# Row sums of the small products moved from GpSimd to VectorE, and pairs 2, 3 and the odd pairs reordered

## The edit

y_sums_1 and y_sums_2 are issued by VectorE instead of GpSimd, at the places shown. n4_quarters, one block of eight operations in pair 3, becomes single operations between others (n4_quarter, n4_sum), and the clearing of p2_b comes behind them. Pair 2 splits the left operands of products 5 and 6 later, and their order in MADE2 is changed. In the odd pairs two low-rank products of TensorE stand before product(4) and no longer in its middle, and on VectorE and ScalarE some operations around Z11 change places. The load of pair 4 has one more wait.

```diff
--- before.py
+++ after.py
@@ -50,7 +50,7 @@
 
 
     MADE1 = (0, 1, 2, None, 3, 4, 5)
-    MADE2 = (0, 1, 2, None, 3, 5, 4)
+    MADE2 = (0, 1, 2, None, 3, 4, 5)
     MADE3 = (1, 2, 0, None, 4, 5, 3)
     MADE4 = (1, 2, 0, None, 3, 4, None)
 
@@ -392,6 +392,7 @@
                 if loads_x and slot == 1 and first:
 
                     sp.wait_ge(y_lo_ready, at_y(2, 0))
+                    sp.wait_ge(x_lo_ready, at_pair(p + 1))
                     sp.wait_ge(xa_done, p + 1)
                     load_x(p + 2, 1)
 
@@ -781,17 +782,13 @@
                 pe.wait_ge(b_sel_loaded[1], 64 * (p + 1))
                 low_rank(a_ps[1], 1, 0)
 
-                def middle():
-                    final_z21(p)
-
-                    pe.wait_ge(z21_ready, p - 3)
-                    pe.wait_ge(b_sel_loaded[0], 64 * (p + 1))
-                    low_rank(c_ps, 0, 0, opens=True).then_inc(lr11_done, 1)
-
-                    pe.wait_ge(m5_ready, p + 1)
-                    low_rank(b_ps, 0, 1).then_inc(lr12_done, 1)
-
-                product(4, p, 0, middle)
+                pe.wait_ge(z21_ready, p - 3)
+                pe.wait_ge(b_sel_loaded[0], 64 * (p + 1))
+                low_rank(c_ps, 0, 0, opens=True).then_inc(lr11_done, 1)
+
+                pe.wait_ge(m5_ready, p + 1)
+                low_rank(b_ps, 0, 1).then_inc(lr12_done, 1)
+                product(4, p, 0, lambda: final_z21(p))
                 product(5, p, 0, lambda: final_z11(p))
                 pe.wait_ge(z_sum_ready, 3 * p + 2)
                 low_rank(a_ps[1], 1, 1).then_inc(lr1_done, 1)
@@ -1066,7 +1063,6 @@
                 y_high(S2_, i, 0)
                 take_m1(p, bank)
                 x_high(4, p, 1, i)
-                x_high(6, p, 1, i)
                 take_m5(p)
                 x_high(5, p, 1, i)
                 wc_high(p)
@@ -1075,6 +1071,7 @@
                 y_high(S4_, i, 0)
                 y_high(S3_, i, 0)
                 y_high(A22_, i, 0)
+                x_high(6, p, 1, i)
                 x_high(2, p + 1, 0, i + 1)
                 x_high(0, p + 1, 0, i + 1)
                 z_high(p, Z11, bank)
@@ -1153,8 +1150,8 @@
                 keep_p4(i, 1)
                 if not last:
                     x_high(2, p + 1, 1, i + 1)
+                z_high(p, Z11, bank)
                 wc_high(p)
-                z_high(p, Z11, bank)
                 if not last:
                     x_high(0, p + 1, 1, i + 1)
                 z_high(p, Z22, bank)
@@ -1220,6 +1217,31 @@
                 hi, lo = y_parts(n)
                 dve.wait_ge(y_hi_ready, at_y(i, g) + n)
                 nc.vector.tensor_tensor(lo, y_raw(n, g), hi.bitcast(F32), ALU.subtract).then_inc(y_lo_ready, 1)
+
+            def y_sums_1(i, g):
+
+                a11, a12, a21, a22 = y_blocks(g)
+                if g == 0:
+                    dve.wait_ge(x_loaded[1], 16 * i)
+                    dve.wait_ge(x_loaded[0], 16 * (i + 1))
+                if isinstance(i, int) and i == 1:
+
+                    dve.wait_ge(small_lo_ready, 2)
+                    dve.wait_ge(small_sum_ready, 3)
+                else:
+
+                    dve.wait_ge(y_lo_ready, at_y(i, g) - 1)
+                nc.vector.tensor_tensor(y_raw(S1_, g), a21, a22, ALU.add).then_inc(y_sum_ready, 1)
+                dve.wait_ge(y_sum_ready, at_four(i, g) + 1)
+                nc.vector.tensor_tensor(y_raw(S2_, g), y_raw(S1_, g), a11, ALU.subtract).then_inc(y_sum_ready, 1)
+
+            def y_sums_2(i, g):
+
+                a11, a12, a21, a22 = y_blocks(g)
+                dve.wait_ge(y_sum_ready, at_four(i, g) + 2)
+                dve.wait_ge(y_lo_ready, at_y(i, g) + S2_)
+                nc.vector.tensor_tensor(y_raw(S4_, g), a12, y_raw(S2_, g), ALU.subtract).then_inc(y_sum_ready, 1)
+                nc.vector.tensor_tensor(y_raw(S3_, g), a11, a21, ALU.subtract).then_inc(y_sum_ready, 1)
 
             def small_low(n):
                 raw, parts = SMALL_RIGHT[n]
@@ -1281,18 +1303,20 @@
                 nc.vector.tensor_tensor(z_parts[1][:, 1, :], src, z_parts[1][:, 0, :].bitcast(F32), ALU.subtract
                                         ).then_inc(z_lo_ready, 1)
 
-            def n4_quarters():
-
-
+            def n4_quarter(n):
+
+                dst, (r, c) = ((T1__, (0, 0)), (T3__, (0, 1)), (T2__, (1, 1)), (N4__, (1, 0)))[n]
+                hi, lo = parts_of(6, r, c)
                 dve.wait_ge(small_lo_ready, 4)
                 dve.wait_ge(prod_done, 12)
-                for dst, (r, c) in ((T1__, (0, 0)), (T3__, (0, 1)), (T2__, (1, 1)), (N4__, (1, 0))):
-                    hi, lo = parts_of(6, r, c)
-                    nc.vector.tensor_tensor(dst, hi.bitcast(F32), lo.bitcast(F32), ALU.add).then_inc(n4_sums, 1)
-                for n, (dst, first, second) in enumerate(((T1__, T3__, T1__), (T3__, T2__, T3__), (T2__, T2__, T1__),
-                                                          (N4__, N4__, T2__))):
-                    dve.wait_ge(n4_sums, 4 + n)
-                    nc.vector.tensor_tensor(dst, first, second, ALU.subtract).then_inc(n4_sums, 1)
+                nc.vector.tensor_tensor(dst, hi.bitcast(F32), lo.bitcast(F32), ALU.add).then_inc(n4_sums, 1)
+
+            def n4_sum(n):
+
+
+                dst, first, second = ((T1__, T3__, T1__), (T3__, T2__, T3__), (T2__, T2__, T1__), (N4__, N4__, T2__))[n]
+                dve.wait_ge(n4_sums, 4 + n)
+                nc.vector.tensor_tensor(dst, first, second, ALU.subtract).then_inc(n4_sums, 1)
 
             def z_sum(p, c, bank, first=False, i=None):
                 if c == Z11:
@@ -1457,21 +1481,23 @@
                 z_low(p - 1, Z21, a_ps[1])
                 small_low(2)
                 small_low(3)
+                y_sums_1(i, 0)
                 xa_low(p, 0)
                 y_low(A12_, i, 0)
                 y_low(S1_, i, 0)
                 y_low(S2_, i, 0)
+                y_sums_2(i, 0)
                 left_sum(4, p, 1)
                 left_sum(5, p, 1)
                 x_low(4, p, 1)
-                x_low(6, p, 1)
                 out_copy(p - 1, Z12)
-                x_low(5, p, 1)
                 add_p1_p6(i, 0)
                 add_p6(i, 0)
                 y_low(S4_, i, 0)
                 y_low(S3_, i, 0)
                 y_low(A22_, i, 0)
+                x_low(5, p, 1)
+                x_low(6, p, 1)
                 out_copy(p - 1, Z21)
                 x_low(2, p + 1, 0)
                 x_low(0, p + 1, 0)
@@ -1492,29 +1518,38 @@
                 out_copy(p - 1, Z12)
                 x_low(4, p, 0)
                 xa_low(p, 1)
+                n4_quarter(0)
+                n4_quarter(1)
                 x_low(5, p, 0)
+                n4_quarter(2)
+                n4_quarter(3)
                 out_copy(p - 1, Z21)
-                dve.wait_ge(m1_ready, p + 1)
-                nc.vector.memset(p2_b[:, :], 0.0).then_inc(p2_cleared, 1)
-                n4_quarters()
                 z_sum(p, Z11, bank)
                 x_low(2, p + 1, 1)
                 z_low(p, Z11, bank)
+                n4_sum(0)
                 x_low(0, p + 1, 1)
                 z_sum(p, Z22, bank)
+                n4_sum(1)
                 z_low(p, Z22, bank)
                 x_low(1, p + 1, 1)
                 z_sum(p, Z12, bank)
+                n4_sum(2)
                 z_low(p, Z12, bank)
+                n4_sum(3)
+                dve.wait_ge(m1_ready, p + 1)
+                nc.vector.memset(p2_b[:, :], 0.0).then_inc(p2_cleared, 1)
                 for n in range(4, 8):
                     small_low(n)
 
             def even_pair(p, i):
                 bank = a_ps[0]
+                y_sums_1(i, 0)
                 y_low(A12_, i, 0)
                 sum_z21_odd(p, i)
                 y_low(S1_, i, 0)
                 y_low(S2_, i, 0)
+                y_sums_2(i, 0)
                 z21_low(p - 1, p2_b[:, :])
                 out_copy(p - 1, Z12)
                 x_low(4, p, 1)
@@ -1526,6 +1561,7 @@
                 add_p6(i, 0)
                 out_copy(p - 1, Z21)
                 x_low(5, p, 1)
+                y_sums_1(i, 1)
                 x_low(2, p + 1, 0)
                 z_sum(p, Z11, bank, i=i)
                 z_low(p, Z11, bank)
@@ -1533,6 +1569,7 @@
                 y_low(A12_, i, 1)
                 y_low(S1_, i, 1)
                 y_low(S2_, i, 1)
+                y_sums_2(i, 1)
                 z_sum(p, Z22, bank)
                 x_low(0, p + 1, 0)
                 z_low(p, Z22, bank)
@@ -1554,14 +1591,14 @@
                 x_low(5, p, 0)
                 sum_z21_even(p, i)
                 z21_low(p - 1, z21_a)
+                z_sum(p, Z11, bank)
                 add_p1_p7(i, 1)
                 if not last:
                     x_low(2, p + 1, 1)
+                z_low(p, Z11, bank)
                 wc_low(p)
-                z_sum(p, Z11, bank)
-                z_low(p, Z11, bank)
+                z_sum(p, Z22, bank)
                 out_copy(p - 1, Z21)
-                z_sum(p, Z22, bank)
```

(11 more changed lines are left out.)

## The program it belongs to

```python
x = x + einsum('bct,bcd->bdt', x, L0_cond_weights[itok_B_1_198])      # x: 128 x 128 x 1024, one 128 x 128 matrix per batch
H = einsum('btd,od->bto', x, W)                                        # W: 1024 x 1024, the same for every batch
xa = einsum('btd,brd->btr', x, A[itok_B_0_6])                          # rank 16, one adapter of 8 per batch
delta = einsum('btr,bor->bto', xa, Bm[itok_B_0_6]) * scalings[...]
return x + H + delta
```

## Where the time went without the edit

| what | value |
|---|---|
| time, median of 3 runs (range) | 1546.29 us (1546.16 to 1546.72) |
| time of the profiled execution | 1544.78 us |
| span of the profiled execution | 1542.9 us |
| TensorE busy (matmul) | 1525.9 us, 99% |
| VectorE busy | 1149.3 us, 74% |
| ScalarE busy | 755.2 us, 49% |
| GpSimd busy | 679.7 us, 44% |
| chain that ended last, by engine | PE 85%, DVE 8%, ACT 4%, issue 3% |
| low part of a row sum on VectorE (L1222, 128x256) | 244 times, 787 ns each |
| the same line with an operand from x_raw (128x256), 400 to 496 us | 4 times, 412 ns each |
| row sums on GpSimd (L1635, L1637, L1644, L1645) | 61 times each, 1136, 901, 928, 1207 ns |

### Its profile

The page is one execution under the profiler, slowest core; times in us unless marked ns, Lnnn a source line. Parts: engine busy times, 40 slices in busy tenths (PEclk is TensorE's granted clock), DMA queues, the critical chain, the costliest instruction groups (busy, mean ns, idle before and its releaser), DMA issues.

```text
span 1542.9 us, 34777 instructions
## 1 busy us (share of the span) xinstructions
PE 1525.9 (99%) x9592; PEld 1289.8 (84%) x9592; DVE 1149.3 (74%) x1817; ACT 755.2 (49%) x1609; POOL 679.7 (44%) x658
## 2 busy tenths in 40 slices
PE   9989999999999999999999999999999999999998
PEld 7768888888888888888888888888888888888887
DVE  7977777777777777777777777777777777777776
ACT  6634544445444455444445445544445544445444
POOL 1244444355444454443544444544435444355441
PEclk9999999999999999999999999999999999999999
DMA  8453445544355444554444554435544445544352
GB/s 286 147 169 112 148 141 173 157 152 130 124 177 165 139 143 137 155 173 146 148 136 131 173 169 140 143 117 172 170 142 141 145 139 173 159 151 129 122 180 85
DMA packets 119525, 233.05 MB, mean 151 GB/s; under 512 B 17874, under 2 KB 50900, under 8 KB 119508
## 3 DMA queue, kind: packets, MB, share of 16 engines
q1 hardware_dynamic: 118596, 231.15, 48.1%
q10 hardware_dynamic: 912, 1.70, 0.4%
HBM read 164.10 MB, written 68.68 MB: 151 GB/s over the span
## 4 chain that ended last, share of the span: by engine, by line
PE 85%; DVE 8%; ACT 4%; issue 3%; DVEq 0%; ACTq 0%; POOL 0%; POOLq 0%
PE a_ps L470 30%; PE b_ps L470 16%; PE d_ps L481 12%; PE c_ps L481 8%; PE xa_ps L490 4%; PE out_ps L505 4%; PE out_ps L507 3%; PE out_ps L506 3%; DVE m L1318 3%; ACT z_parts L921 3%; DVE z_parts L1325 2%; PE a_ps L497 1%; DVE out_b L1376 1%; ACT wc_hi L960 1%; PE a_ps L512 1%
## 5 line engine op out<-in xcount | busy, mean ns | idle before, releaser
L470 PE MATMUL a_ps<-w_parts,x_hi 128*128 128x512 f32 x1536 | 474.9, 390 | 0.2 <-ACT m L937 0.2
L470 PEld LDWEIGHTS a_ps<-w_parts,x_hi 128*128 128x128 f32 x1536 | 288.9, 188 | 59.8 <-ACT m L937 0.7
L470 PE MATMUL b_ps<-w_parts,x_hi 128*128 128x512 f32 x1008 | 313.1, 392 | 0.0
L470 PE MATMUL a_ps<-w_parts,x_lo 128*128 128x512 f32 x768 | 299.6, 390 | 0.0
L1216 DVE TENSOR_TENSOR x_lo<-x_sum,x_hi 128x512 fp32r<-128x512 f32 x252 | 190.7, 757 | 97.3 <-ACT x_hi L850 97.1
L1650 POOL TENSOR_TENSOR wc_raw<-wc_raw,ident 128x128 f32<-128x128 f32 x124 | 84.0, 698 | 371.9 <-DMA wc_raw<-cond_w_dram 371.9
L1222 DVE TENSOR_TENSOR x_lo<-y_sum,x_hi 128x256 fp32r<-128x256 f32 x244 | 184.2, 787 | 65.9 <-ACT x_hi L862 65.0
L470 PEld LDWEIGHTS b_ps<-w_parts,x_hi 128*128 128x128 f32 x1008 | 185.8, 189 | 36.2 <-issue 0.2
L470 PE MATMUL b_ps<-w_parts,x_lo 128*128 128x512 f32 x504 | 196.6, 390 | 0.0
L850 ACT CAST x_hi<-x_sum 128x512 fp32r<-128x512 f32 x252 | 156.7, 622 | 34.6 <-PE a_ps L470 27.8
L470 PEld LDWEIGHTS a_ps<-w_parts,x_lo 128*128 128x128 f32 x768 | 144.3, 188 | 31.3
(11 more groups left out here) (166 smaller groups left out, 2971.6 us busy)
## 6 DMA issues: line engine op xcount, KB each, us to landing
b_sel<-b_scratch SPq DMA_DIRECT2D x508, 128.0 KB, 4.0
x_raw<-x_t_dram SPq DMA_DIRECT2D x63, 1024.0 KB, 5.2
out_dram<-out_a SPq DMA_DIRECT2D x128, 256.0 KB, 2.5
out_dram<-out_b SPq DMA_DIRECT2D x127, 256.0 KB, 2.0
a_sel<-a_t_dram SPq DMA_DIRECT2D x128, 128.0 KB, 4.5
wc_raw<-cond_w_dram SPq DMA_DIRECT2D x128, 64.0 KB, 2.0
arena<-w_t_dram SPq DMA_DIRECT2D x4, 512.0 KB, 6.9
x_raw<-x_t_dram SPq DMA_DIRECT2D x4, 256.0 KB, 5.9
```

The costliest lines, as they stand in the source:

```text
L470: mm = nc.tensor.matmul(bank[:, :], lhs[home[s]][:, t], w_parts[s][:, v, k, :], start=OPENS[s] and k == 0 and v == 0 and lhs is x_hi, stop ...
```

## On the chip

The kernel now needs 4.7% more time.

The changed kernel takes 1618.79 us (median of 4 runs, 1617.16 to 1620.25) against 1546.22 us before: ratio 1.0472, 95% interval 1.0457 to 1.0488, 4.7% slower. 1539.3 us had been forecast.

What follows compares the result with a forecast made beforehand. TensorE was taken to bound the kernel almost everywhere, 1525.9 us busy of a 1542.9 us span. The terms summed as 1546.3 - 8.9 + 1.9 = 1539.3 us, with a range of 1537.0 to 1546.0 us.

Steps and rivals of the forecast that it cites:

- 4.2 us of waiting in pair 3: Pair 3: TensorE's 4.18 us stand for the split Z11 should go once the eight n4_quarters operations are spread.
- 2.9 us of slow clock after it: After the pair 3 stop, 107.8 to 114 us: clock at 0.54 of full loses 2.9 us, to be won back.
- 1.8 us in pair 2: Pair 2: TensorE's 1.8 us wait for the low part of S4 should go, with x_low of products 5 and 6 behind it.
- 8.9 us had been expected: First pairs: total gain claimed from the waits in pairs 2 and 3 and the slow clock, 8.9 us.
- The charge: Start of pair 4 and pair 2: VectorE's added work delays the low part of S1, 1.5 to 2 us, summed as 1.9.
- in the 62 later pairs nothing should change: Later pairs: eight added sums per two pairs cost VectorE some 3.3 us, paid by low parts at 412, not 787 ns.
- The way to the other side: Even pairs: low part of Z22 comes 0.4 us late in 31 pairs, 12 us, time 1551 us; chance of slower 0.09.

## Review

### Why the prediction was wrong

The prediction was 1539.3 us, 7 us faster; the kernel became 72.6 us slower.

**What held: the first pairs, in part.** The prediction read 4.2 us of waiting in pair 3, 2.9 us of slow clock after it and 1.8 us in pair 2 as removable, and charged 1.9 us for new delays. With the row sums alone put back on GpSimd and the rest of the change kept, the kernel took 1533.7 us against 1544.7 us. By the traces its TensorE reached pair 4 8.4 us earlier, where 8.9 us had been expected. The charge was too small: 4.4 us were lost in the next two rounds, to waits of 2.1 and 0.8 us in pair 4 and the clock after them. So 4.0 us were left of the first pairs, not 7.0, and 4.5 us that were not expected came in the loop. In the changed kernel itself TensorE reached pair 4 only 5.4 us earlier, as it also waited 1.3, 0.8 and 0.7 us in pair 2.

**The step that failed: "in the 62 later pairs nothing should change", because VectorE's low parts would run at 412 instead of 787 ns and pay for the eight added sums.** The first half came about: the low parts of the row sums took 487 ns in the mean, 72.6 us less in all. But this was a balance of busy time on an engine that was busy for 74% of the span, where what counts is when single operations end. Even as a balance it did not close: VectorE's busy time rose by 84.4 us (1149.3 to 1233.7), since the second of each four added sums (S2) took 1.37 us in the mean (61 times) where 0.41 us had been assumed, and the low part of A12, an operand of the same products, 1.28 us in the mean where it had taken 0.91 us, 1.76 us in the even pair looked at.

**The main cause.** In every even pair TensorE comes to the small products and needs the low parts of their operands A12, S1 and S2, which VectorE makes. Meanwhile GpSimd makes the left sums, 512 columns wide, for the next pair. A VectorE operation with both inputs in SBUF stands behind a GpSimd sum that began first, until that has ended: a VectorE sum of 8 columns was recorded with 1.27 us beside a GpSimd sum of 1.27 us. An operation with one input in PSUM did not stand: the z21 sum took its usual 0.68 us in the kernel before, while a GpSimd sum ran from 402.70 to 403.89. Before the change GpSimd's own row sums were ahead of its left sums in its queue and held those back to 404.67, 0.78 us after the chain at the head of the even pair (low part of A12, then the z21 sum) had ended. With the row sums gone from that queue the left sums begin 0.1 us after the low part made just before (x_low, ended at 415.27), which releases both engines, and meet the S2 sum and the low part of A12, which the row sums had moved later into the same stretch. The chain took 4.05 us instead of 1.47, and TensorE waited about 0.5 us for A12 and 1.1 us for S1 in each of 30 even pairs: 52.1 us. Another 17.5 us were waits for Z22, one of the even pair's four results. The kernel with the row sums back on GpSimd had 10.5 and 1.8 us of these waits, so 57.3 us of them are the loss's own. TensorE was also busy for 22.8 us more than in that kernel. By the mean granted clocks (0.991 and 0.997) some 10 us of this are the slower clock after the waits. The other 13 us are not accounted for one by one; late starts of matmuls that the recorded durations bridge, as the 0.32 and 0.34 us steps at Z22 where 0.23 us is usual, would be such time.

**How it was shown.** With only the even group's row sums back on GpSimd the kernel took 1558.2 us, with only the odd group's 1605.0 us, with all of them, pair 2's too, 1533.7 us. So the even group is the larger part by far: taking it back wins 60.6 us, taking the odd group back 13.8 us. With the left sums cut to 8 of 512 columns and all row sums in full length on VectorE it took 1525.0 us and no wait for these operands was left in the loop; so the length of the added sums makes no waits without the long left sums. With the row sums cut to 8 of 256 columns and the left sums in full length it took 1541.7 us, with 12.6 us of these waits; so the meeting alone costs little. The loss needs both: the sum has to stand behind the first left sum, and with its full length it ends 0.28 us after that instead of 0.04 us, which makes the low part of A12 start 0.13 us behind the second left sum instead of 0.13 us ahead of it. Holding the left sums back until the head is over took away its waits (52.1 to 1.9 us), but the kernel took 1651.9 us, as the left sums then met the S3 sum and the low part of Z21 and TensorE waited 71.2 us elsewhere. For Z22 the traces show less: the odd group's last two sums stand right ahead of its sum and take 0.76 us, where 0.70 us had been to spare, and the wait went with either edit, the short row sums or the short left sums.

The Trainium skill says the same of the mechanism. Its page "SBUF — State Buffer", section "Who interferes with whom", has it that a VectorE instruction with two SBUF inputs contends with a GpSimd instruction that reads SBUF. The same page of the Trainium skill, section "Summary: rules for kernel authors", adds that the second one to issue "fully blocks" until the first finishes. The traces agree in both directions: 8 columns on VectorE recorded with 1.27 us beside a left sum of 1.27 us, and a left sum of 1.70 instead of 1.35 us where VectorE came first. By that rule the question to ask of the change was not how much GpSimd work is left, but what its left sums would meet once they began earlier.

**The way to the other side was named in the wrong place.** The prediction's rival was Z22 of the even pair, 0.7 us ahead of its use before the change, 0.4 us late after it, 12 us in all. Waits of 16.0 to 17.5 us were measured for it, so that its size was near. But it was 17.5 of 69.6 us of waits. The low parts of S1 and S2, of which the same trace showed how little they had to spare (two operations of 2.70 us together, the second ended at 407.67 where TensorE loaded the weights for S2 at 407.87), were not followed through the loop.

What stays open: how the reorderings that were kept (pair 2, pair 3, the odd pairs) share the gain of 11.0 us, where the other 13 us of TensorE's busy time went one by one, and when the clock falls after waits of this size, as it did in some loop rounds and not in others.

### What to carry to other kernels

An operation taken off an in-order queue can let everything behind it start earlier: before moving it, ask what that now meets. Where two engines can hold each other up, work out the timeline of the one stretch on the path, operation by operation, with the moved work at its new start; a balance of busy time and mean durations did not show it here. Whether VectorE's operation began 0.13 us ahead of GpSimd's or 0.13 us behind it decided here whether it took 0.68 or 1.76 us, so a chain with less than about 1 us to spare (the difference of the two) needs this check.

### What the runs showed that was not expected

TensorE waited in the loop of the kernel before as well, without a wait in the profile. Its timeline at the end of an odd pair (start us, us, engine, line, operation):

```profile
446.13 0.39 PE L470 MATMUL b_ps<-w_parts,x_lo 128*128 128x512 f32 x1
446.35 0.39 PE L497 MATMUL a_ps<-b_sel,xa_t 128*128 128x512 f32 x1
446.85 0.50 PE L505 MATMUL out_ps<-z_parts,wc_hi 128*128 128x512 f32 x1
447.19 0.40 PE L506 MATMUL out_ps<-z_parts,wc_hi 128*128 128x512 f32 x1
```

and that of the kernel with the row sums back on GpSimd:

```profile
441.92 0.39 PE L498 MATMUL a_ps<-b_sel,xa_t 128*128 128x512 f32 x1
442.15 0.39 PE L506 MATMUL out_ps<-z_parts,wc_hi 128*128 128x512 f32 x1
442.38 0.39 PE L507 MATMUL out_ps<-z_parts,wc_hi 128*128 128x512 f32 x1
```

Matmuls of 512 columns start every 0.23 us and are recorded with 0.39 us each. Before, the first one of the split Z22 started 0.50 us after the low rank, and the next 0.34 us later: 0.38 us lost, of which the profile counts none or little as idle, since the recorded 0.39 us bridge most of it. With the low ranks and Z11 earlier the steps are 0.23 us. TensorE's busy time fell from 1525.9 to 1515.3 us with the same matmuls. From pair 8 to pair 58 there are 25 loop rounds; 0.38 us in each would be 9.5 us, an estimate from the one round shown. It fits: this stretch became 4.5 us shorter although 7.5 us of new waits for the low part of S1 stand against it, 12.0 us in all. Which reordering brought it was not tested. TensorE, busy for 99% of the span, thus still had some 10 us to give.
